# Layer-0 relative attention in tiles of 8 heads by 16 queries, with no shifted copy through DRAM

### What does this kernel compute?

```python
def _L0_xattn_ref(query, key, value, Wq, bq, Wk, bk, Wv, bv, Er):
    q = (query @ Wq.T + bq) ...; k, v likewise from ctx     # B H S 8
    QEr = jnp.einsum('bhsd,ld->bhsl', q, Er_s)
    Srel = _skew(QEr)          # row s of QEr shifted so that column t holds Er[255 - s + t]
    QK = jnp.einsum('bhsd,bhtd->bhst', q, k)
    attn = (QK + Srel) / math.sqrt(dh)
    attn = jnp.where(causal[None, None], attn, -jnp.inf)
    attn = jax.nn.softmax(attn, axis=-1)
    return einsum('bhst,bhtd->bhsd', attn, v) ...
...
x = x + _L0_xattn_ref(_layernorm(x), ctx, ctx, ...)
x = x + _L0_ffn_ref(_layernorm(x), ...)      # 16 experts, top 2, computed densely
x = x + _L1_xattn_ref(...)
x = x + _L1_ffn_ref(...)
```

### What does the change do?

The attention of layer 0 is laid out anew. A tile's 128 partitions are now 8 heads by 16 consecutive queries. Er is laid in SBUF in 16 shifted copies of 8 rows each, and the projection of q is made four times over with a mask (`repeated_queries`, `own_tokens`), so that products of 32 rows by 32 columns give the relative part already shifted. The scores of such a tile are these four products and one more with q spread by head (`own_q`, 64 rows), all added in PSUM in fp32; two blocks of 16 queries make a pair, and there are 8 pairs, each computed over no more keys than its block needs. The share of q's bias in the relative part is a table (`shift_bias`), together with the causal mask, and VectorE adds it while it takes the maximum. Transposes run two pairs behind the scores, products with v later still. The skewed round trip through DRAM, the bf16 split of layer 0's q and k and its stacks are gone; the identity matrix is made on GpSimd; all weights are loaded from the start. The projections of layer 1's cross attention keys and values move between the pairs, the pairs of the upper 128 queries come first, and the first two steps of the experts' products for these are made ahead of the rest. 14 dummy matmuls (`busy`) stand ahead of the pairs.

```diff
+BLK = 16
+BLOCKS = SEQ // BLK
+HG = HEADS // 2
+OWN_DVE = 5
+PAIRS = BLOCKS // 2
+QUAD = 4
+SHIFTS = BLK // QUAD
+HALF = PAIRS // 2
+PAIR_ORDER = (*range(HALF, PAIRS), *range(HALF))
+RELW = SEQ + BLK
+BEFORE = SEQ - BLK
...
+    pairs = [("pair", b, i) for i in range(PAIRS + LATE + 2)]
+    return ([("load", b, None), ("busy", b, 9), ("ctx", b, None), ("stat", b, "X"), ("wide", b, None), ("norm", b, ("X", None)), ("turn", b, None),
+             ("k0", b, None), ("q0", b, None), ("rep", b, 0), ("rep", b, 1), ("busy", b, 5)]
+            + pairs[0:1] + [("v", b, 0), ("v_aug", b, 0)] + pairs[1:2] + [("k", b, 2), ("split", b, "k")] + pairs[2:4]
+            + [("v", b, 2), ("v_aug", b, 2)] + pairs[4:8]
+            + [("x1", 1, "attention"), ("stat", 1, "X1")] + pairs[8:9] + [("norm", 1, ("X1", None))] + pairs[9:10] + [("turn", 1, None)]
+            + pairs[10:11] + [("m0_upper", b, 0)] + pairs[11:]
+            + [("m0_upper", b, 1), ("x1", 0, "attention"), ("stat", 0, "X1"), ("norm", 0, ("X1", None)), ("turn", 0, None),
+               ("route", b, 0), ("base", b, "X1")]
             + mix[0:3] + [("rank", b, (0, part)) for part in range(3)] + [("comb", b, 0)] + mix[3:LAG0] + [("spread", b, 0)]
             + mix[LAG0:LAG0 + 3] + [("mask", b, None)] + mix[LAG0 + 3:]
             + [("back", b, "m0")] + norm(b, "X") + [("turn", b, None), ("k", b, 1), ("q", b, 1), ("v", b, 1),
@@ -184,7 +205,7 @@
 
 def number(merged):
...
-        er_s = w2_s[:, :, :].rearrange("p c m -> p (c m)").rearrange("p (h l) -> p h l", h=HEADS)
-        er_all = sb("er_all", [P, SEQ])
+        er_s = sb("er_s", [P, RELW])
+        own_q = sb("own_q", [P, BLOCKS, QUAD, HG, SHIFTS])
+        k_nat = sb("k_nat", [P, SEQ])
+        upto, shift_bias = sb("upto", [P, RELW]), sb("shift_bias", [P, 2, RELW])
+        q_nat = sb("q_nat", [P, SEQ])
+        pT0 = sb("pT0", [P, 3, 8, SEQ])
+        rsum0, nmax0 = sb("rsum0", [P, HEADS]), sb("nmax0", [P, 4 * SETS])
         pick0 = sb("pick0", [80, NEXP, P], BF16)
         pick1 = sb("pick1", [80, NEXP // 2, P], BF16)
 
...
+        rep_q = hid[:, 0, :, :].rearrange("p c t -> p (c t)").rearrange("p (a h r) -> p a h r", a=BLOCKS, r=SHIFTS)
+        sc0 = hid[:, 1:1 + SETS, :, :].rearrange("p s c t -> p (s c) t")
+        wq_rep = pT[:, 0, :].rearrange("p (h r d) -> p h r d", h=HEADS, r=SHIFTS)
...
+        def pair_width(s):
+
+            return 2 * BLK * (s + 1)
+
+        def pair_slot(i, hg, pos):
+            return 4 * (i % SETS) + 2 * hg + pos
+
+        def pair_turns(i):
+
+            return [(2 * i, 1, 0), (2 * i + 1, 2, 1)] if i < HALF else [(i + HALF, 0, 0)]
+
+        def pair_turns_before(i):
+            return 2 * i if i < HALF else i + HALF
+
+        def pair_tile(q):
+
+            return 1 - q // 2
+
 
...
-            def save_g(w):
-
-                sp.wait_ge(g_act, w + 1)
-                sp.wait_ge(g_dve, w + 1)
-                load(g_dram[2 * w:2 * w + 2].rearrange("h s l -> s h l"), g_out[:, 2 * w:2 * w + 2, :], g_saved[w])
-
-            def load_rel(w):
-
-
-                sp.wait_ge(g_saved[w], 16)
-                src = bass.AP(tensor=g_dram.tensor, offset=2 * w * P * RELW + P - 1,
-                              ap=[[RELW - 1, P], [P * RELW, 2], [1, RELW]])
-                load(rel[:, 2 * w:2 * w + 2, :], src, rel_loaded[w])
...
             load(X[:, :, :], x_v, x_in)
-            load(er_all[:, :], er, er_in)
-            load(col[:, :], cols, col_in)
-            load(idt[:, :], ident, ident_in)
-            load(wa_s[:, 0:EARLY_WA, :], wa[:, 0:EARLY_WA, :], wa_early_in)
             load(C[:, :, :], c_v, c_in)
+            load(er_s[:, :], er, er_in)
+            load(wa_s[:, FIRST_WA:EARLY_WA, :], wa[:, FIRST_WA:EARLY_WA, :], wa_early_in)
             load(row[:, 0:3, :], rows[:, 0:3, :], bv_in)
+            for what in later:
+                load(*what)
             q_runs = k_runs = q_splits = 0
...
+                if kind == "pair" and HALF - SETS <= arg < HALF:
+
+                    g.wait_ge(pair_turned, pair_turns_before(arg + 1))
+                    k = pair_slot(arg, 0, 0)
+                    g.memset(p0_s[:, k:k + 4, 0:P], 0.0).then_inc(p0_clear, 1)
...
+            def pair(i):
+
+                if i < PAIRS:
+                    if i == 0:
+                        act.wait_ge(p0_clear, 1)
+                    if i >= SETS:
+                        act.wait_ge(pair_turned, pair_turns_before(i - SETS + 1))
+                    if HALF <= i < HALF + SETS:
+                        act.wait_ge(p0_clear, 2 + i - HALF)
+                    w = pair_width(PAIR_ORDER[i])
+                    for hg in range(2):
+                        for pos in range(2):
+                            k = pair_slot(i, hg, pos)
+                            act.wait_ge(pair_max, 4 * i + 2 * hg + pos + 1)
+                            t.done(act.activation(p0_s[:, k, 0:w], sc0[:, k, 0:w], ACT.Exp, bias=nmax0[:, k:k + 1], scale=-1.0),
+                                   pair_exped)
+                if 0 <= i - LATE < PAIRS:
+                    for e, plane, _ in pair_turns(i - LATE):
...
-            def relative(h):
-
-
-                pe.wait_ge(q_whole, 1)
-                if h % GROUP == 0:
-                    pe.wait_ge(er_dve if h < 2 * GROUP else er_pool, h // GROUP % 2 + 1)
-                bank_ = G_BANKS[h % 4]
+            def busy(n):
+
+                free(M)
+                for _ in range(n):
+                    pe.matmul(M[:, 0:P], idt[:, :], idt[:, :], start=True, stop=True)
+
+            def natural_queries(turns):
...
+            def busy(n):
+
+                free(M)
+                for _ in range(n):
+                    pe.matmul(M[:, 0:P], idt[:, :], idt[:, :], start=True, stop=True)
+
...
+            def repeated_queries(hg):
+
+                bank_ = REP_BANKS[hg]
+                if hg == 0:
+                    pe.wait_ge(wq_spread, 1)
                 free(bank_)
-                for half, (lo, hi) in enumerate(((P, SEQ), (0, SEQ))):
-                    c0, c1 = score_cols(0, half)
-                    ins = pe.matmul(bank_[:, c0:c1], q_full[:, P * half:P * (half + 1)], er_s[:, h, lo:hi],
-                                    start=True, stop=True)
-                ins.then_inc(g_mm, 1)
-                read_by(bank_, (g_dve if h % 2 else g_act, h // 2 + 1))
+                tokens = xT[:, :].rearrange("p (a g r) -> p a g r", g=QUAD, r=SHIFTS)
+                n = BLOCKS * SHIFTS
+                for k in range(HG):
+                    for g in range(QUAD):
+                        ins = pe.matmul(bank_[32 * g:32 * (g + 1), n * k:n * (k + 1)],
+                                        wq_rep[:, HG * hg + k, :, :].rearrange("p r d -> p (r d)"), tokens[:, :, g, :],
+                                        start=True, stop=True)
+                ins.then_inc(rep_mm, 1)
+                read_by(bank_, (rep_ready, hg + 1))
+
+            def pair(i, vs):
+
+                if i < PAIRS:
+                    s = PAIR_ORDER[i]
+                    w = pair_width(s)
+                    banks = PAIR_BANKS[i % 2]
+                    if i == 0:
+                        pe.wait_ge(rep_ready, 2)
+                    for pos in range(2):
+                        a = 2 * s + pos
+                        at = SEQ - BLK * (a + 1)
+                        for hg in range(2):
+                            if pos == 0:
+                                free(banks[hg])
+                            for g in range(QUAD):
+                                mine = slice(32 * g, 32 * (g + 1))
+                                pe.matmul(banks[hg][mine, SEQ * pos:SEQ * pos + w],
+                                          rep_q[mine, a, HG * hg:HG * (hg + 1), :].rearrange("p h r -> p (h r)"),
+                                          er_s[mine, at:at + w], start=pos == 0, stop=False)
+                    if i == 0:
+                        pe.wait_ge(own_act, HG - OWN_DVE)
+                        pe.wait_ge(own_ready, OWN_DVE)
+                        pe.wait_ge(k_nat_ready, 1)
+                    for pos in range(2):
+                        for hg in range(2):
+                            mine = slice(HG * DH * hg, HG * DH * (hg + 1))
+                            ins = pe.matmul(banks[hg][:, SEQ * pos:SEQ * pos + w],
+                                            own_q[mine, 2 * s + pos, :, :, :].rearrange("p g h r -> p (g h r)"), k_nat[mine, 0:w],
+                                            start=False, stop=pos == 1)
+                            if pos == 1:
+                                ins.then_inc(pair_scored, 1)
+                                read_by(banks[hg], (pair_max, 4 * i + 2 * (hg + 1)))
+                if 0 <= i - LATE < PAIRS:
+                    pe.wait_ge(pair_exped, 4 * (i - LATE + 1))
+                    for e, _, tc in pair_turns(i - LATE):
+                        bank_ = PAIR_TURN_BANKS[e % 2]
+                        free(bank_)
```

(177 more changed lines are left out.)

279 lines of the change are left out of this document (152 added, 127 removed).

### What did one profiled run look like?

The page is one execution under the profiler, slowest core; times in us unless marked ns, Lnnn a source line. Parts: engine busy times, 40 slices in busy tenths (PEclk is TensorE's granted clock), DMA queues, the critical chain, the costliest instruction groups (busy, mean ns, idle before and its releaser), DMA issues.

```text
span 195.4 us, 3574 instructions; the slowest of 8 cores (189.4 to 195.4 us)
## 1 busy us (share of the span) xinstructions
PE 141.6 (72%) x1132; PEld 113.8 (58%) x1132; DVE 122.0 (62%) x456; ACT 100.0 (51%) x261; POOL 43.8 (22%) x63
## 2 busy tenths in 40 slices
PE   0049880397774999999935889979878975778764
PEld 0028770275442888999923677767645663766653
DVE  2931940286757625526339797977776976799563
ACT  3014330288763386451022679965796963339640
POOL 2999400331401000000099000000000000103351
PEclk9999996559998599999999799999999999699999
DMA  6400579997899994400000540000030000000000
GB/s 86 122 0 26 192 181 215 357 312 248 250 328 317 336 372 180 126 2 0 2 3 16 131 139 0 7 3 20 23 84 0 0 5 2 0 0 3 13 0 15
DMA packets 12663, 20.10 MB, mean 103 GB/s; under 512 B 2876, under 2 KB 10332, under 8 KB 12444
## 3 DMA queue, kind: packets, MB, share of 16 engines
q1 hardware_dynamic: 12644, 19.88, 33.9%
HBM read 15.41 MB, written 4.46 MB: 102 GB/s over the span
## 4 chain that ended last, share of the span: by engine, by line
PE 39%; DVE 23%; DMA 15%; ACT 9%; issue 8%; SPq 3%; POOL 1%; DVEq 0%; ACTq 0%; POOLq 0%
PE bank L969 8%; PE bank L981 7%; DMA g_dram<-rel 5%; PE bank L878 5%; ACT p_s L676 4%; DMA rel<-g_dram 4%; DVE ns L1126 3%; SPq L429 3%; PE bank L864 3%; DVE sc_s L1188 3%; PE bank L902 3%; PE bank L837 2%; DMA q_half<-q_dram 2%; DVE w_s L401 2%; PE bank L800 2%
## 5 line engine op out<-in xcount | busy, mean ns | idle before, releaser
L676 ACT ACTIVATE p_s<-sc_s,nmax 128x256 f32<-128x256 f32 (+1 forms) x96 | 40.1, 482 | 21.4 <-DVE nmax L1188 21.0
L878 PE MATMUL bank<-idt,p_s 128*128 128x128 f32 x176 | 30.9, 298 | 2.4 <-ACT p_s L676 2.2
L1188 DVE CUSTOM_DVE_ANT_0 sc_s<-bank,mbias 128x256 f32<-128x256 f32 x64 | 24.0, 419 | 6.0 <-PE bank L864 5.9
L878 PEld LDWEIGHTS bank<-idt,p_s 128*128 128x128 f32 x176 | 21.5, 151 | 9.3 <-ACT p_s L676 7.6
L800 PE MATMUL bank<-idt,ns 128*128 128x128 f32 x12 | 3.9, 369 | 21.1 <-DVE ns L1126 19.5
L1188 DVE CUSTOM_DVE_ANT_0 sc_s<-bank,rel 128x128 f32<-128x128 f32 (+1 forms) x32 | 9.8, 355 | 12.3 <-POOL rel L582 11.8
L401 POOL TENSOR_SCALAR w_s<-k_full,col 128x256 f32<-128x256 f32 x10 | 9.3, 952 | 34.7 <-PE bank L981 34.7
L969 PE MATMUL bank<-xT,w_s 128*128 128x256 f32 x64 | 16.8, 420 | 0.0
L1196 DVE COPY pT<-bank 128x512 f32<-128x512 f32 (+1 forms) x24 | 15.4, 643 | 2.2 <-PE bank L878 2.0
L800 PEld LDWEIGHTS bank<-idt,ns 128*128 128x128 f32 x12 | 1.7, 169 | 22.5 <-issue 11.7
L668 ACT ACTIVATE pT<-bank 128x512 f32<-128x512 f32 (+1 forms) x24 | 13.4, 557 | 2.6 <-PE bank L878 2.5
(11 more groups left out here) (155 smaller groups left out, 294.8 us busy)
## 6 DMA issues: line engine op xcount, KB each, us to landing
w_s<-w_in SPq DMA_DIRECT2D x8, 512.0 KB, 10.6
g_dram<-rel SPq DMA_DIRECT2D x8, 384.0 KB, 6.0
rel<-g_dram SPq DMA_DIRECT2D x8, 384.0 KB, 7.2
k_stack<-k_dram SPq DMA_DIRECT2D x18, 96.0 KB
wm_s<-wm_in SPq DMA_DIRECT2D x1, 1728.0 KB, 17.1
row<-rows_in SPq DMA_DIRECT2D x1, 640.0 KB, 10.4
k_dram<-k_parts SPq DMA_DIRECT2D x9, 64.0 KB
q_stack<-q_dram SPq DMA_DIRECT2D x1, 576.0 KB
```

The costliest lines, as they stand in the source:

```text
L676: t.done(act.activation(p_s[:, m % 3, lo:hi], sc_s[:, m % 3, lo:hi], ACT.Exp, bias=nmax[:, m % HEADS, j:j + 1], scale=-1.0), exped)
L878: ins = pe.transpose(bank_[:, to:to + P], p_s[:, e % 3, lo:lo + P], idt[:, :])
L1188: t.done(v.tensor_tensor_reduce(sc_s[:, m % 3, lo:hi], score_bank(m)[:, lo:hi], add, -SCALE, BIG, ALU.add, ALU.min, nmax[:, m % HEADS, j:j ...
```

### How long did it take before?

| | us |
|---|---|
| median of 3 runs (lowest, highest) | 196.39 (196.32, 198.65) |
| the profiled execution's own time | 197.15 |
| its span, slowest core | 195.4 (cores 189.4 to 195.4) |
| TensorE matmul busy | 141.6 (72%) |
| VectorE busy | 122.0 (62%) |
| ScalarE busy | 100.0 (51%) |
| GpSimd busy | 43.8 (22%) |

### What did the forecast say?

The relative part's round trip bound the kernel up to layer 0's experts, which would start 6 to 11 us earlier; with 2 us from warm TensorE and 1 from halves made ahead, likeliest 12 us less: 184.5 us, between 176 and 191.

### Faster or slower?

The changed kernel takes 188.79 us (median of 4, 186.5 to 188.94) against 196.35 us; the ratio is 0.96, with a 95% interval of 0.9505 to 0.9695. It is faster, by 7.6 us. Per-core spans are 182.1 to 187.1 us against 189.4 to 195.4. The last two experiments ran on another chip, where most executions of the kernel before fell into a slower state (195.59 to 203.33 us in all), so for these two no ratio is given and their stages are compared.

The account below looks back on a forecast made before the run.

Parts of the forecast that it names:

- the two DMAs of the chain: Relative part's round trip before layer 0's experts: 10.10 and 7.38 us, said to bind there and to be removed.
- 1 us for them: Experts of layer 0: 1 us less from the halves made ahead.
- The start of the pairs: Ahead of the pairs: normalised x transposed at about 7 us, masked projections and copies done at about 14.
- 12 us for the 256 quadrant records: Scores of the 8 pairs: 256 quadrant records at 48 ns each, 12 us.
- 8 for the 64 larger ones: Scores of the 8 pairs: 64 full records at 200 ns at most, up to 12 us, say 8.
- 9 for the transposes: Attention of layer 0: forty-eight transposes at 0.18 us each, 9 us.
- The strongest way to be slower: Pairs: quadrant products one after another or at half clock, some 24 us more, about 203 us; chance of slower 0.06.
- 51 us for the end of the last products with v: Attention of layer 0: 14 + 12 + 8 + 9 + 8 = 51 us, the last 8 for products with v, projections and gaps.
- The tail: From the last products with v to the experts: 7 to 8 us like the old one, partly filled.
- 2 us back in the experts because TensorE would arrive warm: First 24 records of the experts: 308 ns each against 216 later, about 2 us back if TensorE arrives warm.
- The yardstick: Start of the experts before the change, 64.42 us; the forecast had them start 6 to 11 us earlier.
- 3 in the experts: Experts of layer 0: about 2 us from a warm TensorE and 1 us from the halves made ahead.

Follow-up runs that it names:

- The last two experiments: Changed kernel with 13 more dummy products on TensorE in the tail: 185.47 us; changed kernel with transposes one pair behind the scores instead of two: 188.75 us.

### Why was the prediction right, and which of its steps missed?

The forecast was 184.5 us, between 176 and 191, faster; the kernel took 188.8 against 196.4 us. The direction was right and the cause too; the gain was 7.6 us instead of 12, and several terms were mis-sized.

**The main cause.** The kernel before shifted the relative part of the attention by writing it to DRAM and reading it back, and the attention waited for that. With this round trip alone left out of the kernel before (so that the relative part is not shifted), it took 190.1 us, a ratio of 0.972 (0.966 to 0.978), and the experts of layer 0 started 5.1 us earlier in the mean of the eight cores; the whole change gave 0.960 and 5.7 us there. The forecast named the two DMAs of the chain, 10.10 and 7.38 us, as what bound, and put products on TensorE in their place. Both were right: on the slowest core of the changed kernel VectorE waited 11.5 us for TensorE and ScalarE 16.0 us for VectorE in this stretch, and TensorE, between the first and the last score product, only 0.6 us for either of them.

**The rest of the gain.** The experts took 31.4 us from first to last record instead of 33.1. The changed kernel runs 16 records of them ahead, in the tail of the attention. TensorE's clock does not account for the difference. On the cores where the granted clock was back at 1.00 within 3.0 to 3.8 us of the experts' start they took 32.4 to 32.7 us before and 30.9 after; where it was back after 5.6 to 5.9 us, 33.6 to 33.7 and 31.9 to 32.0. No run takes the 16 records out, so that they are the 1.7 us is argued, not shown. The forecast had 1 us for them. Nor does a run take out the 14 dummy products ahead of the pairs; what they gave or cost is open.

**The start of the pairs was sized at 14 us and measured 16.7 to 19.2.** Normalised x, forecast to be transposed at about 7 us, was so at 10.0 on the slowest core, behind the products for the bias table (2.04 us) that waited for Er to land at 7.3. And the step took it that the projections and masked copies would cost what they cost alone. Five masked products of q on VectorE took 4.13 us together on that core, 2.09 us the longest, because GpSimd filled constants at the same time; with GpSimd held back until the masked copies of q were done they took 1.41 us, and the pairs began at 13.5 us in the mean instead of 17.8. Of these 4.3 us the experts saw only 2.3, about 2 us having gone into a stop of TensorE in the first pair, which on every core ended 1.3 to 1.6 us after a packet of instructions had landed. The kernel took 188.3 us then, not told apart from 188.8.

**The pairs themselves were over-sized.** The forecast had 12 us for the 256 quadrant records, 8 for the 64 larger ones and 9 for the transposes; busy were 10.5, 7.1 and 6.9 us. The step that mattered, that products in different quadrants run together, held: 32 records of the first pair came through in 1.29 us on the cores where the granted clock stood at 1.00, 40 ns each, while one lasts 191 to 525 ns. The Trainium skill (TensorE: Matmul & The Clock Gate, Part 3, "The mechanism") says that tiles of 32 by 32 can hold different weights and overlap; the trace agrees with that number. The strongest way to be slower, these products one after another, did not happen. The terms added up to 51 us for the end of the last products with v; on the slowest core these ended at 48.6 us, although the pairs had begun 3 us late.

**The tail came as forecast.** The 7 to 8 us were taken from the last products with v to the experts. On the slowest core it was 7.25 us, from 48.60 to 55.85; over the cores it was 6.6 us in the mean from the start of the last such product, against 6.3 in the kernel before. By its own terms the forecast put the experts at 58 to 59 us and wrote 53 to 58, as the tail was to be partly filled; they started at 55.85 us there, and at 54.8 in the mean. That this is near the middle of the range is in part luck, since the late start of the pairs and their shorter work cancelled. Moving other work out of the tail's way on VectorE and TensorE gained 0.5 us, within the spread of the cores. What does set the length is a chain of short steps that depend on one another, and TensorE's clock. From the last score product to the experts, the three cores of the changed kernel whose granted clock stood at 1.00 up to 53 us took 11.0 to 11.2 us, and the five where it had fallen to 0.50 by then took 12.3 to 13.1.

**The step that failed: 2 us back in the experts because TensorE would arrive warm.** On six of the eight cores it did not: it sits idle in the tail, the granted clock fell to 0.50 (1.2 GHz) before or as the experts began, and on the slowest core the first 24 records took 6.47 us instead of 7.39. Nor would it have paid in full. Two cores of the changed kernel kept 1.00 (2.4 GHz) all the way, and their experts took 30.8 us. Two others, whose clock was back at 1.00 within 3.8 us, took 30.9, and the four where it was back only after 5.7 to 5.9 us took 31.9 to 32.0. With 13 dummy products in the tail the clock stayed at 1.00 on every core, and the experts took 30.7 to 30.8 us on each. The floor of 30.8 is there because TensorE then waits 1.4 us for ScalarE, which loads a table for 1.28 us and only then empties the first banks. So the term is worth 0.6 us in the mean, 1.2 on a core at most. The dummies also brought the tail to 11.1 us on all cores, from 12.2 in the mean. With transposes one pair behind, and no such dummies, all eight cores took 30.8 us as well, so the mean of this stage moves by as much from one execution to the next.

**The yardstick is the largest miss.** The forecast took 64.42 us, the slowest core's start of the experts, as the start to beat. The mean of the cores was 60.5; on that core the first normalisation took 6.4 us instead of 0.6, while GpSimd was at work. With GpSimd held until that normalisation was done the kernel before took 196.1 us, a ratio of 1.002 (0.995 to 1.009), so this loss did not set its median. Of the 8.6 us between the two slowest cores, 5.7 is what the change brings in the mean. A gain of 12 us with 3 in the experts puts their start at 55.4 us. It came at 54.8, 0.6 better; the yardstick was 3.9 us too late, and the experts gave 1.7 instead of 3. That leaves 7.4 us, near the 7.6 measured.

**What did nothing.** Transposes one pair behind instead of two: 188.75 us, and the experts start at 54.4 us in the mean against 54.8.

### What carries over to other kernels?

A transfer to memory and back that only moves data into another shape can be replaced with many small products where TensorE stands idle for it: here TensorE's busy time rose by 10.3 us, 5.6 of them in dummy products, and the kernel fell by 7.6. Before the gain is summed, take each boundary between stages from all cores and not from the slowest one, and count a tail from the same product before and after. Behind a faster stage look for the next holder: here a table load of ScalarE hidden so far behind a cold TensorE.

### What did the runs show of the hardware that I had not expected?

- A product of VectorE on 128x256 fp32, from SBUF to SBUF, took 0.35 us, and up to 2.09 us while GpSimd wrote its constants; ScalarE, at the same kind of work in the same time, stayed at 0.49 to 0.51 us.
- Some idle digits of TensorE are dearer than their length: on the slowest core it was busy 0.88 of 2.00 us from 45 to 47 us, and from 49 to 51 us the granted clock was 0.50. With 13 dummy products it stood at 1.00 through the whole tail on all eight cores; without them it did on two.
- With its start moved 4 us forward, TensorE stopped for 1.7 to 2.3 us inside a row of equal products, on all eight cores behind the same product. It went on 1.3 to 1.6 us after a 16 KB packet of the queue of instructions had landed. That this packet is what it waited for was not tried.
